# A fused two-layer convolution kernel on one Trainium2 core: the last channel mix with channels on partitions instead of pixel columns

## The chip, the cores and the metric

The kernel runs on one core of one Trainium2 chip. All data are 32-bit floats. The metric is the device time of one execution in microseconds (us), as the median of the runs. The profile is of one such execution.

## What is computed

There are 16 images of 192 channels with 128 x 128 pixels. Layer 0 is a group norm followed by a 3 x 3 convolution with the same nine taps for every channel, added to the input. Layer 1 is again a group norm, then a mix of the 192 channels to 48. Sixteen of these go through a 1x1 convolution (`x_0o`), sixteen through a fractional Fourier transform, a change of magnitude and phase and the way back (`ifrft`), sixteen through the same with a plain Fourier transform (`x_1o`). A last 1x1 convolution brings the 48 back to 192 channels, and the input of the layer is added.

```python
x = x + _L0_conv_ref(_gn(x), L0_conv_w, L0_conv_b)      # y below
x = x + _L1_conv_ref(_gn(x), ...)
# inside the second one
x1 = _c1x1(x, conv1_w)                                  # 192 -> 48 channels
x_0, x_05, x_1 = (x1[:, :C0], x1[:, C0:C1 - C0], x1[:, C1 - C0:C1])
...
return _c1x1(jnp.concatenate([x_0o, ifrft, x_1o], axis=1), conv2_w)   # 48 -> 192 channels
```

## The kernel before

`N` = 16 images are worked through one after the other. Constants: `C` = 192, `C1` = 48, `C0` = 16 channels; `G` = 32 groups of `CG` = 6 channels; `Q` = 4 quarters of `GQ` = 8 groups; `PX` = 512 pixels in a run, `STEPS` = 16. The work of one image has five stages.

**Convolution.** The tile `image` holds 192 x 128 numbers on each of 128 partitions, a partition being an image row h. The first quarter of x (48 channels) is loaded into `early`, a part of the tile `area` that is free at the end of the image ahead, the other three quarters into `image`. For each group TensorE does six matmuls (`conv`, L498 to L500) and VectorE makes y from them in `image` (L1106) and takes its statistics (L1109). VectorE also takes the statistics of the next quarter of x (`x_stats`, L1036): all eight groups of quarter q + 1 are taken between the first three groups of quarter q. `x_average` (L483) is in TensorE's program behind the fifth group of a quarter, and waits for them. SyncE issues every DMA of the kernel, in program order; it stores each group of y in `y_px` in DRAM (L387).

**First mix.** y comes back from `y_px` with channels on partitions (`wide` with 128 channels, `narrow` with 64, L377, L381, L406, L411), in two sides of 16 steps of 512 pixels. TensorE mixes 192 channels to 48 (`mix_wide` L537, `mix_narrow` L543), two matmuls side by side on halves of the array. The result is stored in `x1_px` (L400) and comes back into `cat` with rows h on partitions (L427).

**Planes.** The 32 planes of `cat` go through the transforms and the change of magnitude and phase, on all engines.

**Way back.** `back_1` (L680, L681) and `back_2` (L696, L697) bring the planes back. The first 16 are written by GpSimd and ScalarE, the last 16 by VectorE, two at a time (L1274, semaphore `back_copied`, 8 per image). `cat` then holds the 48 inputs of the last mix on rows h.

**Last mix.** There are 64 transposes of 98 columns of `cat` (48 channels and a row of ones, each for two pixel columns w, L728), copied out of PSUM by ScalarE and VectorE in turn (L1278). Then 24 units of 8 matmuls with 98 x 128 weights (L740) against the block matrix `blk_o`, which also carries the bias and the mean that is added; every unit fills two PSUM banks, and VectorE adds them to y in `image` (L1285). A third of the channels (8 units) is finished before the next. SyncE stores a third (L440) in 12-channel parts, 512 bytes at a time, and then loads the next image's x in its place (L445). The eight `x_stats` of the next image's first quarter are spread over the units 4 to 19.

The engines are tied by semaphores alone, and each engine runs its own program in the order written. `to_mixed(n + 1)` follows `to_out(n)` on TensorE.

## Time and profile before

| | us |
|---|---|
| median of 3 runs | 6084.38 (6083.7 to 6093.02) |
| the profiled execution | 6093.12 |
| its span, first to last instruction | 6090.9 |
| TensorE matmuls busy | 5425.3 (89%) |
| VectorE busy | 3585.3 (59%) |
| ScalarE busy | 1854.0 (30%) |
| GpSimd busy | 782.2 (13%) |

The median of the runs is 9 us below the profiled execution. Busy times are sums over the whole span and say little about one stage: each image goes through all five, and a different thing is last in each. One image takes about 377 us.

### The profile page before, as it was taken

Reading aid. Unit: us, or ns where it says so; the run is one execution under the profiler, and the core shown is the slowest. Engines: PE = TensorE matmul, PEld = TensorE weight load, DVE = VectorE, ACT = ScalarE, POOL = GpSimd, SP = SyncE. Lnnn points to the kernel's source line nnn. Section 1 sums busy time; section 2 is a strip of 40 time slices with the busy share of each in tenths; the row PEclk is TensorE's granted clock in tenths of the full one; section 3 lists DMA queues with packets and bytes.
Section 4 is the critical chain, followed back from the end, with each engine's and each line's share of the span. In section 5 each row is a group of like instructions: output and inputs, shape, how many; then the busy total and the mean of one; then the engine's idle time right before and its main releaser. Section 6 shows DMA issues by size and latency. Waiting matters only on the chain.

```text
span 6090.9 us, 80275 instructions
## 1 busy us (share of the span) xinstructions
PE 5425.3 (89%) x27160; PEld 3996.2 (66%) x27160; DVE 3585.3 (59%) x6883; ACT 1854.0 (30%) x2880; POOL 782.2 (13%) x613
## 2 busy tenths in 40 slices
PE   7798897988979889798898988989899898998988
PEld 4584865848658486575856758567585674856747
DVE  7554575546755467464674655646556475564754
ACT  2321413224142241422314223242332423314232
POOL 0200302003020030200202002030120301203011
PEclk9899998999989999899998999999999999999989
DMA  8358093681936819267192762927629186291852
GB/s 201 100 149 225 22 268 85 162 212 26 266 83 169 205 32 264 79 184 190 48 257 70 203 171 69 247 59 212 162 75 246 54 217 157 81 245 49 222 151 83
DMA packets 1382049, 913.38 MB, mean 150 GB/s; under 512 B 31640, under 2 KB 1276904, under 8 KB 1375336
## 3 DMA queue, kind: packets, MB, share of 16 engines
q1 hardware_dynamic: 1381608, 907.70, 57.4%
q8 instruction: 252, 4.13, 0.3%
q14 instruction: 189, 1.55, 0.1%
HBM read 454.59 MB, written 452.98 MB: 149 GB/s over the span
## 4 chain that ended last, share of the span: by engine, by line
issue 86%; POOL 10%; PE 2%; POOLq 0%; DVE 0%; ACT 0%; DVEq 0%; ACTq 0%
POOL area L901 2%; POOL area L897 2%; POOL area L905 2%; POOL area L915 2%; POOL area L909 1%; POOL area L947 1%; PE ps L740 1%; PE ps L680 0%; PE ps L681 0%; PE ps L696 0%; PE ps L697 0%; PE ps L627 0%; PE ps L728 0%; PE ps L646 0%; POOLq L900 0%
## 5 line engine op out<-in xcount | busy, mean ns | idle before, releaser
L897 POOL TENSOR_TENSOR area<-area 128x512 f32<-128x512 f32 (+1 forms) x96 | 128.1, 1334 | 4422.9 <-ACT area L805 4422.9
L740 PE MATMUL ps<-blk_o,area 98*128 98x128 f32 x6144 | 692.4, 275 | 0.0
L740 PEld LDWEIGHTS ps<-blk_o,area 98*128 98x128 f32 x6144 | 688.6, 192 | 0.0
L498 PE MATMUL ps<-image,band 128*128 128x384 f32 x1536 | 629.1, 491 | 0.0
L500 PE MATMUL ps<-image,band 128*128 128x381 f32 x1536 | 616.8, 483 | 0.0
L499 PE MATMUL ps<-image,band 128*128 128x381 f32 x1536 | 616.8, 483 | 0.0
L1151 DVE COPY area<-ps 128x512 f32<-128x512 f32 x128 | 125.4, 1017 | 807.2 <-PE ps L596 807.2
L1106 DVE SCALAR_TENSOR_TENSOR image<-ps,rstd,image 128x768 f32<-128x768 f32 x384 | 387.9, 1010 | 323.6 <-PE ps L500 323.6
L1109 DVE BATCH_NORM_STATS2 yparts<-image 128x6 f32<-128x384 f32 x1024 | 522.4, 552 | 17.5
L1285 DVE TENSOR_TENSOR image<-image,ps 128x1024 f32<-128x1024 f32 x384 | 469.1, 1222 | 105.4 <-PE ps L740 82.6
L499 PEld LDWEIGHTS ps<-image,band 128*128 128x128 f32 x1536 | 292.1, 190 | 203.2
L500 PEld LDWEIGHTS ps<-image,band 128*128 128x128 f32 x1536 | 292.1, 190 | 199.4
L680 PE MATMUL ps<-table,area 128*65 128x256 f32 (+1 forms) x1024 | 337.8, 413 | 81.0 <-POOL area L915 75.9
L498 PEld LDWEIGHTS ps<-image,band 128*128 128x128 f32 x1536 | 284.8, 190 | 174.5
L579 PE MATMUL ps<-table,area 128*128 128x256 f32 x1024 | 305.7, 435 | 91.0 <-DMA area<-x_px 91.0
L1036 DVE BATCH_NORM_STATS2 parts<-image 128x6 f32<-128x384 f32 x768 | 365.3, 544 | 0.0
L760 ACT ACTIVATE image<-image,nmean 128x768 f32<-128x768 f32 x384 | 322.3, 922 | 127.1 <-DVE rstd L1029 127.1
L783 ACT ACTIVATE area<-ps,bias 128x512 f32<-128x512 f32 x256 | 175.9, 687 | 532.8 <-PE ps L543 532.8
L537 PE MATMUL ps<-area,w1s 128*64 128x512 f32 x1024 | 279.3, 630 | 65.8 <-DMA area<-y_px 65.6
L1159 DVE RECIPROCAL area<-area 128x512 f32<-128x512 f32 (+1 forms) x96 | 323.5, 3370 | 3.3
L765 ACT ACTIVATE tiny<-ps,eps_t 128x8 f32<-128x8 f32 x64 | 17.1, 267 | 1011.1 <-PE ps L488 1010.9
L681 PE MATMUL ps<-table,area 128*65 128x256 f32 (+1 forms) x1024 | 322.2, 397 | 0.0
(186 smaller groups left out, 9002.8 us busy)
## 6 DMA issues: line engine op xcount, KB each, us to landing
y_px<-image SPq DMA_DIRECT2D x512, 384.0 KB, 5.1
out<-image SPq DMA_DIRECT2D x256, 768.0 KB, 7.5
image<-x SPq DMA_DIRECT2D x192, 768.0 KB, 9.3
area<-y_px SPq DMA_DIRECT2D x96, 1024.0 KB, 12.5
area<-y_px SPq DMA_DIRECT2D x128, 512.0 KB, 9.0
area<-x SPq DMA_DIRECT2D x64, 768.0 KB, 8.4
x_px<-area SPq DMA_DIRECT2D x224, 192.0 KB, 3.1
area<-x_px SPq DMA_DIRECT2D x256, 128.0 KB, 2.5
```

The source lines that it names most:

```text
L498: mm(o, band[:, 1, :], x, start=True, stop=False)
L499: mm(o[:, :, 1:W], band[:, 0, :], x[:, :, 0:W - 1], start=False, stop=False)
L500: last = mm(o[:, :, 0:W - 1], band[:, 2, :], x[:, :, 1:W], start=False, stop=True)
L680: mm(o, planes_of(k, 0)[:, 2 * p + i, :], real_row(name), start=True, stop=False)
L681: last = mm(o, planes_of(k, 1)[:, 2 * p + i, :], imag_row(name), start=False, stop=True)
L740: last = mm(o[:, :, :, i], turned[0:T, (2 * v + bank) * (w // 2) + i, :], blk_o[0:T, c:c + m, :], start=i == 0, stop=True, skip_group_chec ...
L760: nc.scalar.activation(x, x, ACT.Identity, bias=nmean0[:, g:g + 1]).then_inc(S["centred"], 1)
L1036: linked[2] = v.bn_stats(parts[:, g, 6 * j:6 * j + 6], x_of(c, c + 3))
L1106: v.scalar_tensor_tensor(y, o, rstd0[:, g:g + 1], xc, ALU.mult, ALU.add).then_inc(S["y_out"], 1)
L1109: last = v.bn_stats(yparts[:, i, 6 * j:6 * j + 6], image[:, g * CG + 3 * j:g * CG + 3 * j + 3, :])
L1159: v.reciprocal(lot(j, 3), lot(j, 3)).then_inc(S["inverse"], 1)
L1285: v.tensor_tensor(y, y, o, ALU.add).then_inc(S["final_out"], 1)
```

## The change

The last mix no longer works on `cat` directly. SyncE stores the 32 transformed channels of `cat` in a new DRAM tensor `c1_px` in four parts (`ROWS`: channels 16 to 31, 32 to 39, 40 to 45, 46 and 47) and loads them back with channels on partitions into `rows_o`, each side on its own half of the partitions; the first 16 channels are loaded from `x1_px`. y is read back from `y_px` into `image` in the same form: `y_wide` (128 channels, two sides of 16 steps) and `y_narrow` (64 channels, the sides one above the other). TensorE makes one step with four matmuls of 512 pixels, and VectorE adds PSUM, the constant and y in two instructions. The 64 transposes, their copies, the row of ones and `blk_o` are gone. The result is stored from `image` two steps at a time, 4 KB for each channel. The next image's x still goes into `early` for the first quarter, and its other three quarters into `image` once all that lies there is stored.

```diff
+            def y_back(n):
+                sp.wait_ge(cat_in[len(CATS) - 1], n * 16 + 16)
+                src = y_px[0:128].rearrange("c (s i x) -> c s i x", s=2, x=PX)
+                for i in range(0, STEPS, 8):
+                    for side in range(2):
+                        sp.dma_start(y_wide[:, i:i + 8, side, :], src[:, side, i:i + 8, :]).then_inc(S["y_in"], 16)
...
+                def store(b):
+                    c0, c1 = ROWS[b]
+                    sp.dma_start(c1_px[c0:c1].rearrange("c (h w) -> h c w", w=W), cat[:, c0:c1, :]).then_inc(rows_stored[b], 16)
+
+                def load(src, c0, c1):
+                    for side in range(2):
+                        at_px = side * STEPS * PX
+                        sp.dma_start(rows_o[64 * side + c0:64 * side + c1], src[c0:c1, at_px:at_px + STEPS * PX]
+                                     .rearrange("c (i x) -> c i x", x=PX)).then_inc(S["rows_in"], 16)
...
+            def out_steps(n, p):
+                sp.wait_ge(S["final_out"], n * STEPS + 2 * p + 2)
+                steps = slice(2 * p, 2 * p + 2)
+                dst = out_px[n].rearrange("c (s i x) -> c s i x", s=2, x=PX)
+                for side in range(2):
+                    sp.dma_start(dst[0:128, side, steps, :], y_wide[:, steps, side, :])\
+                        .then_inc(S["out_a0" if p < 3 else "out_a1" if p < 6 else "out_a2"], 16)
+                for side in range(2):
+                    sp.dma_start(dst[128:C, side, steps, :], y_narrow[64 * side:64 * side + 64, steps, :])\
+                        .then_inc(S["out_b0" if p < 2 else "out_b1"], 16)
...
+                y_back(n)
+                rows_out_and_in(n)
+                x_in(n + 1, 0)
+                for p in range(STEPS // 2):
+                    out_steps(n, p)
+                sp.wait_ge(S["out_a1"], n * 96 + 96)
+                x_in(n + 1, 1)
...
-                for u, (c, m, w, v) in enumerate(FINAL_UNITS):
...
-                            last = mm(o[:, :, :, i], turned[0:T, (2 * v + bank) * (w // 2) + i, :],
-                                      blk_o[0:T, c:c + m, :], start=i == 0, stop=True, skip_group_check=True)
+                pe.wait_ge(S["rows_in"], n * 160 + 160)
+                for i in range(STEPS):
+                    if i >= 2:
+                        pe.wait_ge(S["final_out"], n * STEPS + i - 1)
+                    a, b = FINAL_BANK[i % 2]
+                    for side in range(2):
+                        rows = slice(64 * side, 64 * side + C1)
+                        mm(ps[:, a + side, :], w2c[rows, 0:128], rows_o[rows, i, :], start=True, stop=True)
+                    for side in range(2):
+                        rows = slice(64 * side, 64 * side + C1)
+                        last = mm(ps[64 * side:64 * side + 64, b, :], w2c[rows, 128:C], rows_o[rows, i, :],
+                                  start=True, stop=True, skip_group_check=True)
                     last.then_inc(S["final"], 1)
...
+                dve.wait_ge(S["y_in"], n * 192 + 192)
+                for i in range(STEPS):
+                    dve.wait_ge(S["final"], n * STEPS + i + 1)
+                    a, b = FINAL_BANK[i % 2]
+                    y = y_wide[:, i].rearrange("p s x -> p (s x)")
+                    v.scalar_tensor_tensor(y, ps[:, a:a + 2, :].rearrange("p s x -> p (s x)"), const0[:, 0:1], y, ALU.add, ALU.add)
+                    y = y_narrow[:, i, :]
+                    v.scalar_tensor_tensor(y, ps[:, b, :], const0[:, 1:2], y, ALU.add, ALU.add).then_inc(S["final_out"], 1)
+                    if more and 5 <= i < 5 + GQ:
+                        x_stats(n + 1, 0, i - 5)
```

The rows of SyncE at the end of the way back show what is issued there. Before, one wait for the last copy of `back_copied` stands ahead of the loads of x into `early` (in `area`):

```order
L432 ISA
L434 ISA [waits back_copied]
L434 DMA area<-x 128x12x128
L434 ISA
L434 DMA area<-x 128x12x128
```

In the changed kernel the stores and loads of the four parts stand there, up to the last two loads, of two channels each (`c_px` is `c1_px`, `x_px` is `x1_px`); the loads of x come behind them:

```order
L435 DMA area<-x_px 16x8192 [waits back_1]
L435 DMA area<-x_px 16x8192
L444 REGISTER_ALU
L430 DMA c_px<-area 128x16x128 [waits abs_done]
L446 ISA
L430 DMA c_px<-area 128x8x128 [waits back_copied]
L439 ISA
L435 DMA area<-c_px 16x8192 [waits rows_stored0]
L435 DMA area<-c_px 16x8192
...
L452 ISA
L430 DMA c_px<-area 128x2x128 [waits back_copied]
L439 ISA
L435 DMA area<-c_px 6x8192 [waits rows_stored2]
L435 DMA area<-c_px 6x8192
L439 ISA
L435 DMA area<-c_px 2x8192 [waits rows_stored3]
L435 DMA area<-c_px 2x8192
```

Ten DMAs count to `rows_in`, and TensorE's first matmul of the last mix waits for all. On TensorE, where 64 transposes stood behind the last `back_2`, this stands now:

```order
L737 MATMUL ps<-table,area 128x128 [waits back_copied]
L738 MATMUL ps<-table,area 128x128
L737 MATMUL ps<-table,area 128x128
L738 MATMUL ps<-table,area 128x128
L758 ISA
L765 MATMUL ps<-area,w2c 128x512 [waits rows_in]
L765 MATMUL ps<-area,w2c 128x512
L768 MATMUL ps<-area,w2c 64x512 x2
L765 MATMUL ps<-area,w2c 128x512 x2
L768 MATMUL ps<-area,w2c 64x512 x2
L761 ISA
L765 MATMUL ps<-area,w2c 128x512 [waits final_out]
```

From the third step on, each step waits for VectorE's second last one, since there are two sets of PSUM banks. The next image's x is loaded into `image` from here on, behind all stores of the result on SyncE:

```order
L465 DMA out<-image 64x1024
L480 ISA
L470 ISA [waits out_a1]
L470 DMA image<-x 128x12x128
L470 ISA
L470 DMA image<-x 128x12x128
```

Before, the first of these twelve loads stood behind the stores of the first third.

## Rows read from the trace of the kernel before

**Rows 1.** One image in stretches: busy us (instructions) of each engine, TensorE clock, DMA.

```profile
core 0: us, PE busy (x) PEld busy (x) DVE busy (x) ACT busy (x) POOL busy (x), PEclk, DMA share, GB/s
2628.00:2653.00 25.00, 24.84 (x207) 24.76 (x208) 16.93 (x20) 6.10 (x9) 0.00 (x0) 0.93 0.50 128
2653.00:2682.00 29.00, 28.11 (x248) 27.64 (x248) 26.49 (x43) 1.10 (x2) 0.00 (x0) 1.00 0.91 263
2682.00:2728.00 46.00, 43.44 (x137) 25.50 (x138) 34.54 (x89) 14.14 (x18) 0.00 (x0) 1.00 1.09 287
2728.00:2790.00 62.00, 62.00 (x200) 37.09 (x199) 48.76 (x131) 13.97 (x18) 0.00 (x0) 1.00 1.07 267
...
2875.00:2920.00 45.00, 33.92 (x187) 30.73 (x186) 42.53 (x34) 28.66 (x51) 20.85 (x15) 0.85 0.01 1
2920.00:3005.00 85.00, 77.94 (x481) 72.38 (x480) 32.93 (x54) 36.50 (x59) 27.96 (x23) 0.95 0.00 1
```

**Rows 2.** TensorE in order of time, the last mix: start, us, line, shape.

```profile
2628.16 9.07 PE L728 MATMUL ps<-table,area 128*98 128x128 f32 x64 [0.69 <-DVE area L1274]
2637.07 39.47 PE L740 MATMUL ps<-blk_o,area 98*128 98x128 f32 x352
...
2676.94 3.82 PE L740 MATMUL ps<-blk_o,area 98*128 98x128 f32 x32
...
2681.88 0.91 PE L498 MATMUL ps<-area,band 128*128 128x384 f32 x2 [0.58 <-ACT area L760]
```

**Rows 3.** VectorE in order of time, from the last copy to the next image's first groups.

```profile
2627.51 0.42 DVE L1274 COPY area<-ps 128x256 f32<-128x256 f32 x1 [0.95 <-PE ps L697]
...
2692.03 2.84 DVE L1036 BATCH_NORM_STATS2 parts<-image 128x6 f32<-128x384 f32 x6
...
2703.58 0.59 DVE L1042 BATCH_NORM_AGGREGATE xmv<-parts 128x2 f32<-128x12 f32 x7
```

**Rows 4.** TensorE in order of time, first mix: two waits for DMAs and two pairs.

```profile
2821.76 0.37 PE L559 MATMUL ps<-col,w1s 128*64 128x1 f32 x2 [6.40 <-DMA area<-y_px]
...
2829.10 1.07 PE L543 MATMUL ps<-area,w1s 64*64 64x512 f32 x4
2830.11 1.08 PE L537 MATMUL ps<-area,w1s 128*64 128x512 f32 x4
...
2863.06 4.88 PE L579 MATMUL ps<-table,area 128*128 128x256 f32 x12 [5.62 <-DMA area<-x_px]
```

**Rows 5.** Stretches of 1 us around that first wait, columns as in rows 1.

```profile
2818.00:2819.00 1.00, 0.00 (x0) 0.00 (x0) 0.00 (x0) 0.00 (x0) 0.00 (x0) 1.00 0.41 115
2819.00:2820.00 1.00, 0.00 (x0) 0.00 (x0) 0.00 (x0) 0.00 (x0) 0.00 (x0) 0.70 0.13 33
...
2825.00:2826.00 1.00, 1.00 (x4) 0.43 (x2) 0.00 (x0) 0.56 (x1) 0.00 (x0) 0.50 1.09 211
2826.00:2827.00 1.00, 1.00 (x6) 0.53 (x4) 0.00 (x0) 0.52 (x1) 0.00 (x0) 0.89 1.05 217
```

**Rows 6.** VectorE's groups by shape: busy us, mean ns.

```profile
L1285 DVE TENSOR_TENSOR image<-image,ps 128x1024 f32<-128x1024 f32 x384 | 469.1, 1222 | 105.4 <-PE ps L740 82.6
L1106 DVE SCALAR_TENSOR_TENSOR image<-ps,rstd,image 128x768 f32<-128x768 f32 x384 | 387.9, 1010 | 323.6 <-PE ps L500 323.6
L1199 DVE SCALAR_TENSOR_TENSOR area<-ps,table,bias_in 128x512 f32<-128x512 f32 x32 | 24.0, 751 | 32.5 <-PE ps L627 32.5
```

**Rows 7.** SyncE's DMA issues in order of time: start, us, line, count.

```profile
2652.98 10.85 SPq L440 DMA_DIRECT2D out<-image  x5
...
2681.68 14.14 SPq L445 DMA_DIRECT2D image<-x  x5
...
2811.83 5.44 SPq L381 DMA_DIRECT2D area<-y_px  x4
```

**Rows 8.** DMA issues of the page: count, KB each, median us to landing.

```profile
x_px<-area SPq DMA_DIRECT2D x224, 192.0 KB, 3.1
area<-x_px SPq DMA_DIRECT2D x256, 128.0 KB, 2.5
table<-tables SPq DMA_DIRECT2D x1, 1098.0 KB, 5.2
```

**Rows 9.** SyncE's issues at the end of the last image.

```profile
6043.84 41.17 SPq L452 DMA_DIRECT2D out<-image  x16
```

**Rows 10.** A stretch in which only those stores run, columns as in rows 1.

```profile
6045.00:6055.00 10.00, 10.00 (x92) 10.00 (x91) 6.70 (x6) 0.00 (x0) 0.00 (x0) 1.00 1.00 284
```

More of the change, by code:

```diff
@@ L429, in _, with x_in @@
+            def x_in(n, q):
+                for i, c in enumerate(parts_of(q)):
+                    sp.dma_start(x_of(c.start, c.stop), x_v[n, :, c, :]).then_inc(loaded[q][i], 16)
             with sp.Fori(0, N - 1) as n:
@@ L446, in _ @@
+                sp.wait_ge(S["out_b1"], n * 192 + 192)
+                x_in(n + 1, 3)
             y_out_and_in(N - 1)
             x1_out_and_in(N - 1)
-            for third in range(3):
-                sp.wait_ge(S["final_out"], (N - 1) * NF + READY[third])
-                for k, c in enumerate(ALL_PARTS):
-                    if third * C // 3 < c.stop <= (third + 1) * C // 3:
-                        sp.dma_start(out_v[N - 1, :, c, :], image[:, c, :]).then_inc(stored[k // LOADS][k % LOADS], 16)
@@ L453, in _ @@
-            for q in range(Q):
-                for i in range(LOADS):
-                    sp.wait_ge(stored[q][i], N * 16 + (0 if q else 16))
+            y_back(N - 1)
+            rows_out_and_in(N - 1)
+            for p in range(STEPS // 2):
+                out_steps(N - 1, p)
+            for name, total in (("out_a0", N * 96 + 96), ("out_a1", N * 96), ("out_a2", N * 64), ("out_b0", N * 64), ("out_b1", N * 192)):
+                sp.wait_ge(S[name], total)
         @block.tensor
```

172 lines of the change are left out of this document (64 added, 108 removed).

## The prediction

> **What bounds the kernel now.** I read the busy shares of the page first: TensorE at 89% looks like the bound, but that is a mean over five stages. So I cut one image out of the middle of the trace and read it in stretches [rows 1]. TensorE is busy nearly throughout in the last mix and the convolution. The DMA engines are saturated there too: a share of 0.91 to 1.09 and 263 to 287 GB/s from 2653 to 2790, and then idle from 2875 to 3005 (1 GB/s). So the change adds its traffic where there is room, as far as the reading back of y goes, but it also touches a stretch in which TensorE and DMA are both full.
>
> The stretch to be replaced runs from the end of VectorE's last copy, 2627.9 [rows 3], to the first matmul of the next convolution, 2681.9 [rows 2]: **54.0 us**. TensorE sets it: 9 us of transposes, 39.5 and 3.8 of mixing, no wait over 0.7. The order of time on TensorE shows the 64 transposes as one row and the mixing as two.
>
> **What the change puts there.** I split the new stretch in three: G, from the last copy to the first matmul of the mix; F, from there to the first matmul of the convolution; D, what the convolution loses by late loads.
>
> *G.* Nothing like it exists before: TensorE has 0.69 us of idle time there [rows 2]. Now the last two channels must be stored in DRAM and loaded back. Alone, a store of 192 KB lands in 3.1 us and a load of 128 KB in 2.5 [rows 8]. The same trip is made between the first mix and the planes, and TensorE waits 5.6 us for it [rows 4]. But here the load moves two rows of 32 KB for each side, and the small loads of the first mix show how rows travel: while six-row loads ran, the share was 0.41, some 6.6 of 16 engines, at 115 GB/s, so 17.5 GB/s for each busy engine [rows 5]. I read this as a row staying on one engine. Two sides of 32 KB on one engine take 64 / 17.5 = 3.7 us. The loads of the 8, the 6 and the 2 channels share their lowest engines and queue: the first is issued just ahead of the last store, at about 2627, and delays it to a landing at about 2634; the second occupies its engines until about 2636.4, the third until 2640.1. TensorE saw the end of the six-row load at 2821.8, when the DMA had fallen silent by 2820 [rows 4, 5]: 1 to 2 us more. That gives 14; as the store may slip between packets, I take **G = 13**. The lower bound is the known trip with the longer row, 5.6 + 3.7 - 0.5, less what may overlap: 8. The upper is three row loads in series with both landings, 3 x 3.7 + 3.1 + 1.8 = 16. A gain isn't possible, since the work is new and TensorE has nothing else to do.
>
> *F.* A step has a wide pair and a narrow pair of matmuls of 512 pixels. In the first mix a pair on halves of the array takes 1.01 us (2829.10 to 2830.11, [rows 4]); so 2.0 for a step. After the 6.4 us wait the granted clock was 0.50 until 2826, though TensorE had worked since 2821.8 [rows 4, 5]: for some 4 us at 1.2 GHz instead of 2.4 the first step costs 4.1. VectorE: 1024 columns are 256 more than L1106's 768. Between that row (1010 ns) and 512 columns (751) lies 1.01 ns a column, so 1.27 and 0.75 [rows 6], 2.0 together, of which a little overlaps the next instruction: 1.9. Statistics cost 0.95 for a pair (six in 2.84, [rows 3]). With two sets of banks the steps without statistics come every 2.1 us, the eight with them every 2.85. So VectorE starts at 4.1, and adds 5 x 2.1 (14.6), 8 x 2.85 (37.4), step 13 with the aggregation 2.8 (40.2), step 14 1.9 (42.1), then the deviation, the centring and semaphores, 2: **F = 44**. The bounds are 42 (nothing but VectorE's own work and a 2 us first step) and 47 (2.0 for each VectorE pair, statistics at 1.1). So VectorE becomes the bound of this stage, where TensorE was; the 42.5 us of TensorE's mixing were no longer than that, and only the transposes are really gained.
>
> *D.* VectorE takes the statistics of the second quarter of x from 10.2 us after the first matmul of the convolution, and has aggregated them at 22.3 [rows 2, 3]. TensorE's program holds `x_average` there, so any delay goes to TensorE one for one. Before, the loads into `image` were issued from 2681.7 on behind two thirds of the stores, the first one earlier [rows 7]. Now all 12.6 MB of results stand ahead of them. The first two steps are done 8.3 us after F begins; at 284 GB/s, the rate of such stores alone [rows 10], the stores run until 54, ten after the convolution has begun. A load of 12 channels is 0.79 MB, 2.7 us at 287 GB/s [rows 1]; with 2 us of landing the four are there 15, 18, 20 and 23 us after the start. Carried through VectorE's order of work, the aggregation ends at 28: 5.8 late. Now the new stores have runs of 4 KB. The one large transfer with long runs, the table, moves 1098 KB in 5.2 us [rows 8], about 340 GB/s if 2 us of it are latency. At that rate the stores end with VectorE's last pair, at 50, and the delay is 2.6. I take **D = 3**, with 0 and 6 as bounds.
>
> The Trainium skill, in *DMA: Bandwidth & Descriptors* (Specifications), gives 512 bytes as the size from which a transfer runs at line rate. By that rule longer runs gain nothing, D would be 6 and the time 6215. I keep 3, since the table's row speaks for the faster one.
>
> *Hidden or gone.* y is read back in 12.6 MB, 45 us, from about 2875, where the DMA is idle for 130 us [rows 1]: no cost; if something else needed that room it could cost no more than these 45. The stores and loads of the first 46 channels lie beside `back_1` and `back_2`. The constants of the old matrix are 1 us of VectorE in the first mix, beside waits for DMAs: nothing. The chain at the end of the convolution, 6.4 us [rows 4], stays: it is a round trip and not a backlog, and the backlog behind the stores is of the same size.
>
> **The sum.** G + F + D = 13 + 44 + 3 = 60 against 54: +6 us for each of 15 images that have a next one, +90. The last image: its first store was issued at 6043.8, 25 us after its last copy by the pattern above, and the span ends at 6090.9 [rows 9], 72 after the copy. Now: 13 + 8.3 + 1, then 44 of stores and 2 of landing, 68: -4. Together +86. Against the profiled execution's 6093.1 that is 6179; its own median is 9 lower, so **6170**.
>
> **Rivals.**
> *The mix really is shorter (faster).* If loads slip between each other, G = 8; if VectorE's pairs overlap well, F = 42; with fast stores D = 1. That is 51, -3 for each image, and -9 for the last: 6084 - 54 = **6030**. For it: the trip at the first mix took 5.6 us in all [rows 4]. Against it: three row loads on the same engines. It decides at G + F + D = 54; with F as forecast, G must be under 9.
> *The wide pairs don't run side by side (slower still).* They use 48 rows and all 128 columns, and no row shows two such tiles at once. One by one a record of 512 columns costs 4 x 39.47 / 352 = 0.45 us [rows 2], the four of a wide pair 1.8, a step 2.8, and TensorE is as long as VectorE's longest steps: 15 x 2.8 + 2.2 for the clock and some 4 behind, F = 49. That is +11 for each image: **6250**.
> The Trainium skill, *TensorEngine Tiling (Array Packing)* (Key Properties), says that tiles on different parts work in parallel, but that a change of the tiling mode drains the array. Here the mode changes twice a step. By the drain the rival gains weight; the first mix changes the mode at every pair too, and holds 1.01 [rows 4], so I leave it at a small chance.
> *They cancel.* G = 9 to 10, F = 43, D = 1 to 2: 54, and the time stays within 12 us of 6084.
> *The change doesn't do what it says:* the transposes and their copies are surely gone; nothing speaks for this.
>
> **Chances.** Slower as forecast 0.52, the unpaired matmuls 0.14, cancelling 0.10, faster 0.24. A measurement of this kernel can tell about 0.2% (12 us) from no change. So slower 0.66, same 0.10, faster 0.24. The range reaches from the faster case to the second rival: 6030 to 6255; the forecast's own is 6100 to 6225.
>
> **What would show it.** G: an idle row of TensorE of 8 to 16 us ahead of L765, released by a DMA into `area`; under 9 the forecast falls. F: L765 pairs at 1.0 us each, a step every 2.85 us while statistics run, and idle time of VectorE behind TensorE only without them. 1.8 us for a wide pair is the second rival. D: an idle row of VectorE ahead of L1036 with x as releaser, some 3 us in the second quarter's statistics, and as much in TensorE ahead of L483. In the planes no group should be longer beside the reading of y. The prediction is wrong if the DMAs of the two channels spread over all engines, or if the clock stays at 0.50 through the mix.

## The result and the profile after

The changed kernel takes 6681.23 us, the median of four runs (6672.45 to 6693.95), against 6084.04 for the kernel before. The ratio is 1.0988, with a 95% interval of 1.0967 to 1.1009. The direction was forecast, the size was not: +597 us instead of +86, far outside the range. The profiled execution took 6686.65 us, with a span of 6684.8.

The page of the changed kernel: busy shares, TensorE's granted clock in 40 slices, the main DMA queue, and the costliest groups of the last mix.

```profile
span 6684.8 us, 70314 instructions
...
PE 5652.0 (85%) x22038; PEld 3402.9 (51%) x22038; DVE 3512.5 (53%) x6882; ACT 1777.1 (27%) x2752; POOL 781.5 (12%) x612
...
PEclk9879788797887978879788797997979979798797
...
q1 hardware_dynamic: 1220908, 1192.92, 68.3%
...
L765 PE MATMUL ps<-area,w2c 48*128 48x512 f32 x1024 | 531.5, 1137 | 381.1 <-DMA area<-c_px 381.1
L1296 DVE SCALAR_TENSOR_TENSOR image<-ps,const,image 128x1024 f32<-128x1024 f32 x256 | 328.4, 1283 | 787.7 <-PE ps L768 787.7
...
L768 PE MATMUL ps<-area,w2c 48*64 48x512 f32 x1024 | 504.2, 1084 | 0.0
```

Two groups hold most of the loss. L765 and L768 have 1024 records each, of 1137 and 1084 ns. Four such records make a pair, which takes 2.0 us where the prediction reckoned with 1.0. And ahead of L765 TensorE is idle for 381.1 us, 23.8 for each of the 16 images, released by the loads from `c1_px`. VectorE waits 787.7 us for L768: in this stage it is not the bound.

One image from the middle, with the split of the prediction (G: last copy to first matmul of the mix; F: from there to the first matmul of the convolution; then the convolution):

| us | before | forecast | after |
|---|---|---|---|
| G | | 13 | 24.5 |
| F | | 44 | 63.5 |
| G + F | 54.0 | 57 | 88.0 |
| convolution | 128.3 | 131.3 (D = 3) | 134.5 |
| rest of the image | 195.3 | 195.3 | 193.9 |

The last copy of the last image ends at 6020.7 before and at 6591.5 after: 570.8 us more for 15 images, 38.1 for each. Behind it come 70.2 us before and 93.3 after. 570.8 + 23.1 = 593.9 is the whole difference of the two spans.

The image in the table is not quite the average one. Over the 15 images that have a next one, G is 23.4 us (20.7 to 25.6), F 63.5 and the convolution 133.8, and before the convolution is 128.9. That is +37.9 for an image, so the rest of an image takes as long as before, within 0.2 us.

The stretches of this image, which answer to [rows 1]: the trip through DRAM, the mix, the convolution with two pieces of it for later, and the two stretches of the planes in which y is now read back.

```profile
core 0: us, PE busy (x) PEld busy (x) DVE busy (x) ACT busy (x) POOL busy (x), PEclk, DMA share, GB/s
2857.00:2882.00 25.00, 0.11 (x1) 0.00 (x0) 0.42 (x1) 1.28 (x1) 0.00 (x0) 0.51 0.66 122
2882.00:2946.00 64.00, 63.88 (x133) 14.01 (x134) 38.44 (x61) 2.44 (x4) 0.00 (x0) 0.50 0.62 199
2946.00:3080.00 134.00, 130.00 (x400) 76.82 (x399) 97.54 (x256) 27.05 (x36) 0.00 (x0) 0.96 0.90 228
2966.00:2971.00 5.00, 1.22 (x4) 0.38 (x2) 4.92 (x17) 0.00 (x0) 0.00 (x0) 0.94 1.19 290
2971.00:2976.00 5.00, 4.77 (x9) 2.95 (x10) 4.58 (x14) 0.00 (x0) 0.00 (x0) 0.50 1.18 290
3145.00:3190.00 45.00, 34.15 (x180) 30.48 (x179) 40.80 (x34) 29.50 (x53) 20.92 (x15) 0.87 0.96 289
3190.00:3275.00 85.00, 79.23 (x486) 73.68 (x484) 34.92 (x54) 37.14 (x60) 27.94 (x23) 0.95 0.26 44
```

The second row holds the largest part of the loss: the granted clock is 0.50, 1.2 GHz, for 64 us, while TensorE is busy for 63.88 of them. Before, the same place had 0.93 to 1.00 [rows 1]. The row from 3145 shows the reading of y at a DMA share of 0.96, where there was 0.01, and TensorE and VectorE as busy as before in this stage.

TensorE in order of time (start, us, line, shape, idle time ahead in brackets), to be held against [rows 2]:

```profile
2882.12 2.08 PE L765 MATMUL ps<-area,w2c 48*128 48x512 f32 x4 [25.01 <-DMA area<-c_px]
2884.12 1.97 PE L768 MATMUL ps<-area,w2c 48*64 48x512 f32 x4
2886.02 2.08 PE L765 MATMUL ps<-area,w2c 48*128 48x512 f32 x4
...
2943.25 1.97 PE L768 MATMUL ps<-area,w2c 48*64 48x512 f32 x4
...
2945.60 1.63 PE L540 MATMUL ps<-area,band 128*128 128x384 f32 x2
...
2971.23 0.60 PE L523 MATMUL ps<-xmv,table 128*128 128x8 f32 x2 [4.00 <-DVE xmv L1061]
```

A step comes every 3.90 us from the first to the last, and there is no wait between steps: TensorE is the bound. The last row is the convolution's wait for the statistics of x. Before, TensorE had two waits of 1.27 and 1.29 us on the way there; now it has one of 4.00.

SyncE's issues around the last copy (start, us, line, count). L430 is `store`, L435 `load`, L470 the load of x into `early`:

```profile
2856.22 0.38 SPq L430 DMA_DIRECT2D c_px<-area  x1
2856.72 0.77 SPq L435 DMA_DIRECT2D area<-c_px  x2
2857.61 0.38 SPq L430 DMA_DIRECT2D c_px<-area  x1
2863.36 7.13 SPq L435 DMA_DIRECT2D area<-c_px  x4
2870.72 14.93 SPq L470 DMA_DIRECT2D area<-x  x4
```

And these are the DMA issues of the last two stores (count, KB each, median us to landing), beside [rows 8]:

```profile
c_px<-area SPq DMA_DIRECT2D x16, 384.0 KB, 7.4
...
c_px<-area SPq DMA_DIRECT2D x16, 128.0 KB, 12.4
```

The store of the last two channels was issued 0.04 us after the last copy and took 12.4 us to land, behind the row loads issued at 2856.72. Only then could the last row loads go out, at about 2870, and they took until 2882.

### The profile page after: what moved, and what is told of

It reads as the page before. It is cut to its first block, busy times and chain, and to the rows that moved or that the text cites. A ratio compares the mean times of both kernels' runs of the same rounds, so it can differ in the third digit from the quotient of the medians.

```text
span 6684.8 us, 70314 instructions
## 1 busy us (share of the span) xinstructions
PE 5652.0 (85%) x22038; PEld 3402.9 (51%) x22038; DVE 3512.5 (53%) x6882; ACT 1777.1 (27%) x2752; POOL 781.5 (12%) x612
## 4 chain that ended last, share of the span: by engine, by line
issue 87%; POOL 10%; PE 2%; POOLq 0%; DMA 0%; DVE 0%; ACT 0%; DVEq 0%; SPq 0%; ACTq 0%
POOL area L923 2%; POOL area L919 2%; POOL area L927 2%; POOL area L937 2%; POOL area L931 1%; POOL area L969 1%; PE ps L765 0%; PE ps L768 0%; PE ps L721 0%; PE ps L722 0%; DMA c_px<-area 0%; PE ps L737 0%; PE ps L738 0%; PE ps L668 0%; DMA area<-c_px 0%
## 5 line engine op out<-in xcount | busy, mean ns | idle before, releaser
L765 PE MATMUL ps<-area,w2c 48*128 48x512 f32 x1024 | 531.5, 1137 | 381.1 <-DMA area<-c_px 381.1
L1296 DVE SCALAR_TENSOR_TENSOR image<-ps,const,image 128x1024 f32<-128x1024 f32 x256 | 328.4, 1283 | 787.7 <-PE ps L768 787.7
L1128 DVE BATCH_NORM_STATS2 yparts<-image 128x6 f32<-128x384 f32 x1024 | 522.3, 552 | 17.5
L765 PEld LDWEIGHTS ps<-area,w2c 48*128 48x128 f32 x1024 | 128.7, 307 | 747.0 <-DMA area<-c_px 384.1
L768 PE MATMUL ps<-area,w2c 48*64 48x512 f32 x1024 | 504.2, 1084 | 0.0
L788 ACT ACTIVATE area<-area,nmean 128x768 f32<-128x768 f32 x128 | 109.0, 925 | 1182.6 <-DVE dev L1071 1182.6
## 6 DMA issues: line engine op xcount, KB each, us to landing
image<-y_px SPq DMA_DIRECT2D x128, 512.0 KB, 19.5
```

The source lines that it names most:

```text
L765: mm(ps[:, a + side, :], w2c[rows, 0:128], rows_o[rows, i, :], start=True, stop=True)
L768: last = mm(ps[64 * side:64 * side + 64, b, :], w2c[rows, 128:C], rows_o[rows, i, :], start=True, stop=True, skip_group_check=True)
L788: nc.scalar.activation(x, x, ACT.Identity, bias=nmean0[:, g:g + 1]).then_inc(S["centred"], 1)
L1128: last = v.bn_stats(yparts[:, i, 6 * j:6 * j + 6], image[:, g * CG + 3 * j:g * CG + 3 * j + 3, :])
L1296: v.scalar_tensor_tensor(y, ps[:, a:a + 2, :].rearrange("p s x -> p (s x)"), const0[:, 0:1], y, ALU.add, ALU.add)
```

## The experiments

Two questions were open. Why does the clock stay at 0.50: because of the idle time ahead (theory B), or because of matmuls that use only 48 of 128 rows (theory A)? And what in the trip takes 24.5 us instead of 13: the issue order, the number of loads, their short runs, the loads of x, or the way in which rows travel? Each difference is against the changed kernel at 6681.2 us unless another is named. G, F and convolution are from one image in the middle of each run unless an average is named; averages are over the 15 images that have a next one. All but the last two kernels of this section were timed once, and the four times of the changed kernel spread over 21 us, so a difference of less than some 20 us says little by itself.

### 64 rows for each half

```diff
-                              (r_w1, w1[0:C0, :]), (w2c[0:C1, :], w2_t), (w2c[64:64 + C1, :], w2_t), (r_bs, ws_b), (r_bf, wf_b),
+                              (r_w1, w1[0:C0, :]), (r_bs, ws_b), (r_bf, wf_b),
...
-                        rows = slice(64 * side, 64 * side + C1)
+                        rows = slice(64 * side, 64 * side + 64)
...
+            v.memset(w2c[:], 0.0)
```

> The changed kernel with one edit: the weights of the last mix lie in 64 rows of each half of the array (16 of them zero), so each matmul uses 64 rows instead of 48. Theory A (matmuls that use 48 of 128 rows don't bring the clock back): with 64 rows, as in the narrow pairs of the first mix, the clock rises some 4 us into the mix, F falls from 63.5 to about 44 us and the time by 16 x 19 to about 6370. Theory B (the clock is lost in the 24 us wait, and the steps coupled to VectorE keep it down): clock and time stay, 6680.

6326.3 us: 355 less. G 23.6, F 42.6, convolution 133.0. The same four matmuls, with 16 rows of zero weights added to each half, and the clock comes back. The windows and TensorE's timeline of this run:

```profile
2741.00:2744.00 3.00, 3.00 (x8) 0.29 (x4) 0.00 (x0) 0.00 (x0) 0.00 (x0) 0.50 0.48 134
2744.00:2747.00 3.00, 3.00 (x12) 0.80 (x12) 2.41 (x3) 0.00 (x0) 0.00 (x0) 0.95 1.11 309
2747.00:2783.00 36.00, 29.79 (x116) 7.23 (x112) 35.20 (x59) 0.92 (x1) 0.00 (x0) 1.00 0.91 302
```

```profile
2740.47 2.08 PE L767 MATMUL ps<-area,w2c 64*128 64x512 f32 x4 [24.01 <-DMA area<-c_px]
...
2744.35 1.13 PE L767 MATMUL ps<-area,w2c 64*128 64x512 f32 x4
2745.41 1.08 PE L770 MATMUL ps<-area,w2c 64*64 64x512 f32 x4
```

TensorE waited 24 us here too, and its first step still took 3.9 us at 0.50. From then on a wide pair takes 1.1 us and VectorE is nearly always busy (35.20 of 36 us). That is the F of the prediction, 42.6 for 44.

### 128 rows with zero weights

Both sides in one matmul: `w2w` has 48 rows of weights for its side and zeros elsewhere, `w2n` is block diagonal. No halves of the array are used.

```diff
-                        mm(ps[:, a + side, :], w2c[rows, 0:128], rows_o[rows, i, :], start=True, stop=True)
-                    for side in range(2):
...
+                        mm(ps[:, a + side, :], w2w[:, side, :], rows_o[:, i, :], start=True, stop=True)
+                    last = mm(ps[:, b, :], w2n[:], rows_o[:, i, :], start=True, stop=True)
```

> The changed kernel with one edit: the last mix reads all 128 rows, two wide matmuls with zero weights for the other side and one narrow matmul with block-diagonal weights, one after the other. It has three matmuls of 512 columns on the whole array for a step instead of four in two pairs: 2.7 us at 2.4 GHz, 5.4 at 1.2. Theory A: the clock rises within some 4 us, F is 46 to 50 us, the time about 6400 to 6470. Theory B: the clock stays at 0.50, F is 86 us, the time about 7050. Also tells which of 64 and 128 rows is enough.

6407.0 us. F 45.6, convolution 133.3, G 24.1. TensorE in order of time:

```profile
2780.61 1.88 PE L769 MATMUL ps<-area,w2w 128*128 128x512 f32 x4
2782.32 1.02 PE L770 MATMUL ps<-area,w2n 128*128 128x512 f32 x2
```

Now the wide matmuls run one by one, 1.88 us for what takes 1.1 side by side, and a step takes 2.57 us. This also prices the second rival of the prediction: had the pairs not run side by side, F would have been some 46, not 49. The clock is at 2.4 GHz here as well.

### No trip through DRAM

All 48 rows are loaded from `x1_px` ahead of time, so that the mix works on the untransformed channels, which leaves the transforms out of the result, and TensorE comes to it almost without a wait.

```diff
-                load(x1_px, 0, C0)
+                load(x1_px, 0, C1)
...
-                load_back(0)
...
-                load_back(2)
-                load_back(3)
...
-                pe.wait_ge(S["rows_in"], n * 160 + 160)
+                pe.wait_ge(S["rows_in"], n * 32 + 32)
+                pe.wait_ge(S["back_copied"], n * PAIRS + PAIRS)
```

> The changed kernel with the trip of the 32 transformed channels through DRAM taken out of the path: their stores stay, but all 48 rows of the mix are loaded from the first mix's tensor at the start of the second half of the way back, so the last mix works on untransformed channels. G falls from 24.5 to about 1 us under both theories (-380 us). Theory A: the mix starts at 2.4 GHz and the clock falls within it; F stays at 55 to 63 us, the time 6180 to 6310. Theory B: the clock never falls, F is 42 us, the time about 5960 to 6000.

6329.3 us. G is 0.2, F 63.2, convolution 133.2. Windows around the start of the mix:

```profile
2724.00:2727.00 3.00, 2.14 (x18) 1.77 (x18) 0.85 (x2) 0.58 (x1) 0.00 (x0) 1.00 0.81 193
2727.00:2730.00 3.00, 3.00 (x8) 0.43 (x8) 0.00 (x0) 0.00 (x0) 0.00 (x0) 0.53 1.15 344
2730.00:2790.00 60.00, 60.00 (x126) 12.79 (x125) 38.03 (x61) 3.40 (x3) 0.00 (x0) 0.50 0.77 245
```

The clock is 1.00 until the mix starts and 0.50 for the 60 us after it, though there was no 24 us wait. The fall itself can't be laid to the 48 rows. TensorE had gaps of 0.23 and 0.63 us just ahead, in some images of this run the clock falls before the first matmul of the mix (by up to 0.8 us), and the kernel before shows the same fall at the same place:

```profile
2627.00:2632.00 5.00, 4.31 (x25) 4.04 (x24) 1.26 (x3) 1.20 (x2) 0.00 (x0) 0.66 0.50 143
2632.00:2637.00 5.00, 5.00 (x47) 5.00 (x46) 3.95 (x6) 3.22 (x6) 0.00 (x0) 1.00 1.20 291
```

There, with transposes that use 128 rows, the clock is back at 1.00 within 4 us, in each of the 15 images that show the fall. With 48 rows it doesn't come back in any of the 16 images. Theory B is refuted: without the wait the clock stays at 0.50, and with the wait, and steps that are coupled to VectorE, it rises once there are 64 rows. Theory A is shown for what follows the fall: with 48 rows the clock doesn't rise again, with 64 or 128 it does. That 48 rows also pull a clock of 1.00 down isn't shown. The added rows of the first run hold zero weights and change nothing in the result.

### One load for the last 16 channels

```diff
-                load_back(1)
...
-                load_back(2)
-                load_back(3)
+                for b in (1, 2, 3):
+                    sp.wait_ge(rows_stored[b], n * 16 + 16)
+                load(c1_px, 2 * C0, C1)
```

> The changed kernel, but channels 32 to 47 come back in one load of 16 rows for each side, behind the last store, instead of three loads of 8, 6 and 2 rows. Theory C (a row stays on one DMA engine, and the three row loads queue on the same lowest engines): G falls from 24.5 to about 10 to 12 us and the time by 200 to about 6480. Theory D (the wait is the latency of the stores, or the loads of x issued behind): G stays above 20.

6601.8 us: 79 less. G 18.6 (-5.9), F 63.5, convolution 134.2. Over all images TensorE's idle time ahead of the mix falls from 381.1 to 294.0 us, 5.4 for each. The row loads of 512 KB took 9.2 us to land; that is the median of both sides, some 7.3 us for the first side and 11.2 for the second. The last store, with no row load of 8 channels ahead of it, landed in 6.4 us instead of 12.4, half of what was lost there. After the loads have gone out at 2832.5, the DMA engines move them in two bursts:

```profile
2833.00:2834.00 1.00, 0.00 (x0) 0.00 (x0) 0.00 (x0) 0.00 (x0) 0.00 (x0) 0.50 3.03 426
2834.00:2835.00 1.00, 0.00 (x0) 0.00 (x0) 0.00 (x0) 0.00 (x0) 0.00 (x0) 0.50 0.66 98
2835.00:2836.00 1.00, 0.00 (x0) 0.00 (x0) 0.00 (x0) 0.00 (x0) 0.00 (x0) 0.50 0.00 0
2836.00:2837.00 1.00, 0.00 (x0) 0.00 (x0) 0.00 (x0) 0.00 (x0) 0.00 (x0) 0.50 0.85 98
2837.00:2838.00 1.00, 0.00 (x0) 0.00 (x0) 0.00 (x0) 0.00 (x0) 0.00 (x0) 0.50 2.82 328
2838.00:2839.00 1.00, 0.00 (x0) 0.00 (x0) 0.00 (x0) 0.00 (x0) 0.00 (x0) 0.50 0.85 98
```

Each side is one burst and they follow each other about 4 us apart: 512 KB in 4 us is 131 GB/s, less than half of the 284 of [rows 10], although 16 rows give each of the 16 engines one. The share counts a packet's whole time where it starts, and a row of 32 KB is one packet. In the second burst (0.85 + 2.82 + 0.85) x 16 engines over 16 packets makes 4.5 us for a row, 7.3 GB/s for each engine.

### The last 16 channels straight across

Each channel goes from `cat` to its row of `rows_o` inside the chip, without DRAM, as soon as its pair is copied: 64 runs of 512 bytes for each channel and side.

```diff
+                def across(c0, c1):
+                    for c in range(c0, c1):
+                        for side in range(2):
+                            sp.dma_start(rows_o[64 * side + c:64 * side + c + 1].rearrange("c i x -> c (i x)").rearrange("c (h w) -> c h w", w=W),
+                                         cat[64 * side:64 * side + 64, c:c + 1, :]).then_inc(S["rows_in"], 16)
```

> The changed kernel, but the last 16 channels go straight from the tile with rows on partitions to the tile with channels on partitions, one transfer for each channel and side in 64 runs of 512 bytes, without DRAM; channels 16 to 31 still go through DRAM. Theory C (a row of 32 KB stays on one DMA engine at some 8 GB/s, and three such loads follow each other): G falls from 24.5 to 5 to 8 us, F stays at 63.5, the time falls by 16 x 17 to about 6410. Theory D (the wait is the latency of any transfer into channels on partitions): G stays above 15.

6630.5 us: 51 less. G 20.2, where much less was expected; F 63.5, convolution 133.2. One step fewer in the chain, but a transfer of 32 KB took 9.7 us to land. Two things are mixed in this run: the row load of channels 16 to 31 stands in front of 20 of these transfers, and each writes into a single partition. The last run of this section takes them apart in part.

### The loads of x behind the first stores

```diff
+                out_steps(n, 0)
...
-                for p in range(STEPS // 2):
+                for p in range(1, STEPS // 2):
```

> The changed kernel, but the loads of the next image's first quarter are issued behind the first stores of the result instead of right behind the loads of the last two channels. Theory C: G stays at 24 us and the time within 20 us of 6680. Rival E (the four loads of x, 3.1 MB, crowd out the last row loads): G falls to 17 or less.

6648.4 us, 33 less. G 20.2 in this image; over all images TensorE's idle time ahead of L765 falls from 381.1 to 336.7 us, 2.8 for each. So the loads of x, issued from 2870.72 on, take part in the delay, but they are not its core.

### Three remedies at once

64 rows, the last 16 channels straight across, and the second quarter of x loaded ahead of the last two stores of the result:

```diff
-                for p in range(STEPS // 2):
+                for p in range(6):
...
+                out_steps(n, 6)
+                out_steps(n, 7)
```

> The changed kernel with three edits: 64 rows for each matmul of the last mix (zero weights in 16), the last 16 channels straight across without DRAM, and the loads of the second quarter of x issued ahead of the last two stores of the result. By A, C and the reading of the late loads: G 5 to 8, F 43, the convolution 128 us instead of 134.5; that is 50 us against 54 of the kernel before, and a time of about 6010 to 6050, faster than both kernels.

6270.1 us. G 21.0, F 42.5, convolution 132.4. The statistics of x now end 23.6 us into the convolution, 1.3 later than before the change (22.3), and yet the convolution of this image is 4 us longer than before. It is one of the long ones: the average is 130.2, against 128.9 before. TensorE's waits in it:

```profile
2763.99 0.39 PE L521 MATMUL ps<-xmv,table 128*128 128x8 f32 x2 [1.27 <-DVE xmv L1060]
...
2791.06 0.60 PE L521 MATMUL ps<-xmv,table 128*128 128x8 f32 x2 [4.16 <-DVE xmv L1060]
```

In the changed kernel the convolution waits for `y_out` only from the fourth group on. TensorE runs three groups ahead and then meets the same limit as one wait of 4.16 us, after which the clock is down at 0.50; before, it was two waits of 1.3, in this image at full clock.

### Short runs in DRAM

On top of the one load, `c1_px` gets a gap of 16 bytes after each line of 512, so that the loads back move runs of 512 bytes, as the stores did already. The store and the load are written to match.

```diff
-        c1_px = nc.dram_tensor("c1_px", [C1, H * W], f32, kind="Internal").ap()
+        c1_px = nc.dram_tensor("c1_px", [C1, H, W + 4], f32, kind="Internal").ap()
```

> The kernel of e4_one_load with one further edit: the DRAM tensor of the trip has a gap of 16 bytes behind each 512, so the row loads move in runs of 512 bytes and not of 32 KB; rows and engines stay the same. Theory C1 (a single run of 32 KB moves slowly, some 8 GB/s on an engine, and the run's length is the cause): the two loads of 16 rows take half the time or less, G falls from 18.6 to 14 or less. Theory C2 (what is slow is many bytes into few partitions, whatever the runs): G stays at 17 to 20.

6712.2 us, 110 more than with the one load alone. G 24.0; the row loads land in 11.0 us instead of 9.2, and the last store in 11.5 instead of 6.4. So cutting the rows into short runs gains nothing, and long runs are not what makes a row slow. What the short runs cost by themselves stays open, since the gap changed the addresses too: the stores, whose runs are as long as before, became slower as well (1024 KB land in 6.7 us instead of 4.5).

### One load, 64 rows, x earlier, the old waits

These three edits and the convolution's waits as before the change; the loads of the next image's first quarter stay where they were:

```diff
-                if g >= 3:
-                    pe.wait_ge(S["y_out"], n * G + g - 2)
+                if g >= 2:
+                    pe.wait_ge(S["y_out"], n * G + max(g - 2, 1))
```

> The changed kernel with four edits: 64 rows for each matmul of the last mix, one load of 16 rows for the last 16 channels, the second quarter of x ahead of the last two stores of the result, and the waits of the convolution for VectorE as in the kernel before (each group from the third on). Expected from e1 and e4: G 18.6, F 42.5, the convolution back at 128.3 us; 61 + 128.3 against 54 + 128.3, a time of about 6190. If the convolution stays at 132 or more, the waits aren't its cause.

6197.0 us, where about 6190 was expected. G 17.6, F 42.4, convolution 129.2 (on average 18.2, 43.3 and 127.7). The convolution's waits are short again:

```profile
2745.94 0.91 PE L544 MATMUL ps<-area,band 128*128 128x384 f32 x2 [2.18 <-DVE image L1130]
...
2759.05 0.39 PE L527 MATMUL ps<-xmv,table 128*128 128x8 f32 x2 [1.29 <-DVE xmv L1066]
```

### The old waits alone

The changed kernel with the diff just shown and nothing else.

> The changed kernel with only the waits of the convolution put back as they were (each group from the third on waits for VectorE's group two before, the third for the first). The changed kernel's TensorE runs three groups ahead and then waits 4.0 us in one piece, and its clock falls to 0.50 for some 4 us. If that loss costs what I read, 2 to 3 us for each image, the time falls by 30 to 45 to about 6640; if the late loads alone set the stage, it stays at 6681.

6700.8 us: no gain, where 40 were expected. The convolution takes 133.8 and one wait of 4.11 stays. With x late, the old waits don't split it. The averages over the images price the two: the convolution takes 133.8 us in the changed kernel, 133.6 with the old waits alone, 130.2 with x earlier but without the old waits (the run of three remedies), and 127.7 with both; before the change it took 128.9. The clock goes the same way. It falls to 0.50 within the first 28 us of the convolution in all 15 images of the changed kernel and of the run with the old waits alone, in 14 of 15 with x earlier, and in none with both. Before the change it fell in 7 of 15, and those convolutions took 129.8 us, where seven others at full clock took 128.5.

### Rows on every third partition

The one load again, but channels land three partitions apart: 16 rows of a load over 46 partitions instead of 16 neighbours. The weights are laid out the same way; bytes, runs and number of row loads are unchanged.

```diff
-                        sp.dma_start(rows_o[64 * side + c0:64 * side + c1], src[c0:c1, at_px:at_px + STEPS * PX]
+                        at = 64 * side + c0 // C0
+                        sp.dma_start(rows_o[at:at + ST * (C0 - 1) + 1:ST], src[c0:c1, at_px:at_px + STEPS * PX]
```

> The kernel of e4_one_load with one further edit: the 48 rows of a side lie interleaved, so that the 16 channels of one load go to every third partition (48 partitions apart from end to end) instead of 16 neighbours; the weights are loaded in the same order. Theory C3 (what makes a row load slow, about 4 us for 16 rows of 32 KB, is that its rows are neighbours and share a narrow way into the on-chip memory): the two loads of the path take half the time, G falls from 18.6 to 13 or less, the time from 6602 to 6510 or less. Theory C4 (an engine that fills one row moves some 8 GB/s wherever the row is): G stays at 17 to 19.

6562.0 us: 40 less than with neighbouring rows (34, if each is held against the kernel before on its own chip: 6085.1 and 6091.3). G 15.6 for 18.6, and the row loads land in 8.1 us for 9.2. TensorE's idle time is 253.9 us, for 294.0.

### Everything, and rows on every fourth partition

The run of the old waits, with the spread of the last experiment on every fourth partition:

```diff
-        STEPS, PX = 16, 512
+        STEPS, PX, ST = 16, 512, 4
```

> The kernel of e9_one_load_fixed (6197 us) with the rows of a side interleaved over all 64 partitions, every fourth for one load. Under C3 G falls from 17.6 to about 12, and the image to about 12 + 42.4 + 129.2 against 54 + 128.3 of the kernel before: 6100 to 6115, within 0.5% of the kernel before. Under C4 it stays at 6190 to 6200.

Over ten runs 6087.5 us, against 6085.1 for the kernel before: a ratio of 1.0000, from 0.9989 to 1.0011. G 11.2, F 43.6, convolution 129.1; together 183.9, against 182.3 before. On average it is 10.9 + 42.6 + 127.7 = 181.3, against 182.9 before, and the rest of an image is as much longer. Against the run with the old waits and neighbouring rows that is 109 us less, or 102 if each is held against the kernel before on its own chip (6092.8 there); only the spread differs. TensorE's idle time ahead of the mix is 179.9 us, for 297.0 there: 7.3 for each image. Windows of this run: the wait, the slow first step, the rest of the mix.

```profile
2632.00:2643.00 11.00, 0.08 (x2) 0.08 (x2) 0.00 (x0) 1.28 (x1) 0.00 (x0) 0.64 0.68 156
2643.00:2647.00 4.00, 4.00 (x10) 0.89 (x12) 0.06 (x1) 0.00 (x0) 0.00 (x0) 0.50 1.19 290
2647.00:2686.00 39.00, 33.21 (x124) 8.05 (x124) 37.14 (x61) 0.49 (x1) 0.00 (x0) 0.98 0.97 303
```

The same DMA issue with rows on neighbouring partitions, then every third, then every fourth, from three runs:

```profile
area<-c_px SPq DMA_DIRECT2D x64, 512.0 KB, 9.2
```

```profile
area<-c_px SPq DMA_DIRECT2D x64, 512.0 KB, 8.1
```

```profile
area<-c_px SPq DMA_DIRECT2D x64, 512.0 KB, 6.2
```

These are medians of the first and the second side. A row's packet takes 4.1, 3.4 and 2.3 us on average. The destination partitions set the rate. The Trainium skill, *SBUF — State Buffer* (Door 1: The DMA port swizzle), says that four neighbouring partitions, and the four that lie 32 further, share one port for DMAs. By that table the rows of such a load put at most 4 on a port as neighbours, 3 with every third partition and 2 with every fourth. The trace agrees in order: 9.2, 8.1 and 6.2 us. The ports themselves no row shows.

### Straight across once more, with spread rows

The last experiment, but with the last 16 channels straight across; the transfers of three pairs go ahead of the row load of channels 16 to 31, those of five pairs behind it.

```diff
-                store(1)
-                load_back(0)
...
+                across(2)
+                sp.wait_ge(rows_stored[0], n * 16 + 16)
+                load(c1_px, *ROWS[0])
+                for u in range(3, PAIRS):
+                    across(u)
```

> The kernel of e12_all_spread, but the last 16 channels go straight across on the chip, a transfer for each channel and side, as they are finished; only channels 16 to 31 go through DRAM. If the trip through DRAM (a store of 3.3 us, then a load of 6.2) sets G in e12, G falls from 11.2 to 7 or 8 and the time by 15 x 3.5 to about 6030, faster than both kernels. If transfers into a single row (0.5 us each in e5_direct, 32 of them) are as long in sum, G stays at 11 to 14 and the time at 6085 to 6130.

6123.0 us over eight runs, a ratio of 1.0055 (1.0038 to 1.0072) to the kernel before. G 12.4, F 43.3, convolution 127.8. A 32 KB transfer lands in 3.5 us instead of 9.7, so what lies in front of it, the slow row load above all, had been most of that price, and not the single partition. (The row load is spread here and lands in 6.4 us instead of 9.5; the order of the last transfers is the same.) Now SyncE is the bound: it issues the last 20 transfers one after the other.

```profile
2636.13 14.06 SPq L454 DMA_DIRECT2D area<-area  x20
```

No version here beats the kernel before.

## Why the prediction was wrong in size

**What bounded the kernel before** was read rightly: TensorE in the stretch from the last copy to the convolution, 54.0 us, and free DMA in the planes.

**F, the term that failed most: "for some 4 us at 1.2 GHz instead of 2.4 the first step costs 4.1".** The first step does cost 3.9. But the prediction let the clock rise after it, since it had risen so after the wait in the first mix [rows 5], where the matmuls use 128 or 64 rows. With 48 rows it stays at 0.50 for the whole mix: 16 steps of 3.90 us, F = 63.5 instead of 44, 19.5 us for each image, or 293 in 15 images. The prediction named this as what would make it wrong and gave it no price and no chance. The price could have been had from its own numbers: twice 2.0 us a step, 16 times, is 64. The other parts of F held. The pairs run side by side (1.1 us at full clock), the two wide instructions of VectorE take 1.28 and 0.74 us (1.27 and 0.75 expected), and with the clock back F is 42.6 (on average 42.8).

**"So VectorE becomes the bound of this stage"** holds with 64 rows (busy 35.20 of 36 us), and not in the changed kernel, where it waits 1.0 to 2.0 us a step for TensorE.

**G, the term of 13 us: "a row staying on one engine ... 17.5 GB/s for each busy engine", and "64 / 17.5 = 3.7 us".** It measured 24.5, and 23.4 on average. The picture of three row loads in series, with the last store held behind them, was right; their prices were not. The store was to land at 7 us after its issue and took 12.4; the rest took another 12. That a row stays on one engine is borne out: a row is one packet of 32 KB. The step that failed is its price, 32 / 17.5 = 1.9 us for a row. On neighbouring partitions a row takes 4.5 us while 16 run at once, and in the changed kernel the packets of the six- and two-channel loads follow each other in chains, each 2.3 to 3.6 us, from 2869.6 until 2881.4. The row that had the engines to itself, at 2860.6, took 1.2 us. Read from TensorE's idle time, one load in place of three is worth 5.4 us for each image (381.1 to 294.0), and the spread of the rows 7.3 (297.0 to 179.9), with nothing else altered in either; G is then 10.9 on average. The loads of x issued later were worth 2.8 in the changed kernel; that edit isn't in the run with 10.9. The upper bound of 16 was made of the prediction's own 3.7 us three times, and so shared its error; it was no bound. The prediction named only the opposite mishap, that the DMAs would spread over all engines.

**D, the term of 3 us.** The late loads cost what was forecast: the statistics of x end 25.6 us into the convolution instead of 22.3, 3.3 later. But the convolution of this image is 6.2 us longer, and 4.9 on average. The rest comes from the clock, by a part of the diff that the prediction passed over, the waits for `y_out`: TensorE goes three groups ahead, the delay falls in one wait of 4.00 us, and the clock sinks there. The rows from 2966 and from 2971 above show it: TensorE has work for 1.22 of 5 us, and in the next 5 the clock is 0.50. The two short waits of before left it at 1.00 in this image [rows 1]; in 7 of 15 images it fell there too. By the averages x earlier takes back 3.6 of the 4.9 us, and the old waits, worth nothing alone, another 2.5 on top of it. (x earlier was run together with 64 rows and with the last 16 channels straight across, which by themselves gave 133.2 and 133.1 on average.)

**Hidden or gone.** y read back costs nothing, as forecast: 289 GB/s beside engines as busy as in [rows 1]. The rest of the image is 1.4 us shorter in the image shown, and the same within 0.2 us on average, so nothing is seen of the old matrix's constants.

**The last image** was to be 4 us shorter and is 23 longer, by the same two terms. Its G is 22.1 us instead of 13, and from the first matmul of the mix to the end it takes 71.2 us where 55 were forecast: the stores keep up with the slow mix, and the end comes with the mix's own last step.

**The sum by measured terms,** averaged over the images: 23.4 + 63.5 + 4.9 = 91.8 against 53.9 gives +37.9 for an image, where 38.1 was measured. 15 times 38.1, and 23 for the last, is 594. In the one image of the table it is 24.5 + 63.5 + 6.2 = 94.2, +40.2, because its G is long and the convolution before is one of the short ones.

**The rivals.** "The mix really is shorter" and "they cancel" needed G under 10, which not even the best of the arrangements reached (10.3 to 11.3). "The wide pairs don't run side by side" is refuted by the 1.1 us pair. The Trainium skill's drain at a change of the tiling mode (*TensorEngine Tiling (Array Packing)*, Key Properties), which the prediction weighed for it, can't cost much here: with 64 rows, wide and narrow pairs follow each other at 1.06 us with a change of mode each time, where a matmul of 512 columns on the whole array takes 0.86 us from start to start. Whether the 0.2 us between them is the drain no run separates.

**What stays open.** What makes the clock fall at the end of the way back, before the change as well as after it; why the six-row loads of the first mix showed 17.5 GB/s for an engine; how much of the 2.3 to 3.6 us of a row beside the loads of x is due to those; how the stores come to be slower when the loads ahead of them are; and whether a row count between 48 and 64 brings the clock back.

## What to carry to other kernels

When a stage is rewritten for fewer, larger matmuls, count the rows of the array that each uses, and read the granted clock of the nearest stretch with as few: here 16 rows of zeros on each half brought 355 us back. A change of layout that goes through DRAM to a few partitions should be one load, with its rows spread over the partitions, and as little as possible issued ahead of its last store. One image of sixteen can mislead by 2 us in a term; average a term over the images before it is split. And when the clock falls at some instruction, look whether it fell there before the change too. Last, a term whose failure is named in a prediction deserves its price and its chance there; the same holds for a small edit of a wait at the edge of the diff.

## What the runs showed of the hardware

- Matmuls with 48 rows on each half, back to back for 60 us, run at a granted clock of 0.50 from start to end, with a wait of 24 us ahead or without one. In the kernel before the clock falls at the same place and is back at 1.00 within 4 us, under transposes that use 128 rows. With 64 rows, 16 of them zeros, it is 0.95 in the stretch from 3.5 to 6.5 us after the start and 1.00 from there. The Trainium skill, *TensorE: Matmul & The Clock Gate* (Part 1: The HAM clock gate), says that the default is throttled and activity releases it. The 64-row run agrees with that; with 48 rows the records show TensorE busy for 63.88 of 64 us and no release.
- A load of 512 KB into 16 rows lands in 9.2 us on neighbouring partitions, 8.1 on every third and 6.2 on every fourth (medians of two sides issued one behind the other), with the same bytes and runs. A row of 32 KB is one packet, of 4.1, 3.4 and 2.3 us on average.
- A small store behind such loads waits for them: 128 KB took 12.4 us behind a load of 8 neighbouring rows, 6.4 without it and 3.3 when the rows ahead were spread.
- Row loads in runs of 512 bytes from lines 528 bytes apart land in 11.0 us, in runs of 32 KB in 9.2; stores of 512-byte runs to such lines are slower as well, 6.7 us for 4.5.
- SyncE needs 14.06 us for 20 small transfers across partitions, 0.7 for each.
